# Attention with a third score bank and later transposes, and a delta-rule scan that takes q·k whole from TensorE

## The chip, the cores and the metric

The kernel runs on one core of one Trainium2 chip. What is measured is the device time of one execution in microseconds. One profiled execution gives the trace from which all rows here come.

## The reference, cut to what matters

Two transformer-like layers over x of 2048 rows and 512 columns. Layer 0 is causal attention with rotary positions (16 heads of 32) and a mixture of experts. Layer 1 is a gated delta-rule recurrence (16 heads of 128), which the kernel computes in chunks of 128 rows, and a ternary matrix product.

```python
# layer 0, attention
scores = jnp.einsum('bhqd,bhkd->bhqk', q, k) / math.sqrt(D)
scores = jnp.where(causal, scores, -jnp.inf)
attn = jax.nn.softmax(scores, axis=-1)
op = jnp.einsum('bhqk,bhkd->bhqd', attn, v)
...
# layer 1, the scan
def step(S, inp):
    qt, kt, vt, gt, bt = inp
    S = S * jnp.exp(gt)[..., :, None]
    u = (vt - jnp.einsum('bhk,bhkv->bhv', kt, S)) * bt[..., None]
    S = S + kt[..., None] * u[..., None, :]
    ot = jnp.einsum('bhk,bhkv->bhv', qt, S)
    return (S, ot)
```

In chunked form the output of a row needs, among other terms, the product of its own q and k (the decay cancels there): the diagonal of q times k, one number for each row and head.

## The kernel before

The kernel is a chain of phases, each with its own semaphores and a barrier at its end. The change touches two of them.

**phase_attention.** Work is cut into items: a pair of heads and a group g of 512 queries (g = 0 to 3, which is `i % NG`). There are 8 pairs and 4 groups, 32 items, in 4 turns of a loop with 8 items each. An item goes through four stages in four successive slots:

- Stage 0, `s`: TensorE computes scores with the queries on partitions, 8 (g + 1) products into the score banks psS, taken in turn (the last of a row block adds the causal mask by a second product), and VectorE takes the row maximum out of each bank. At the end `m_`, five small VectorE operations, splits the negated maxima into three bf16 parts.
- Stage 1, `mt`: TensorE turns the three parts onto rows (psM) and ScalarE copies them into q1, where they act as extra features, so that the second score product comes with the maximum already subtracted.
- Stage 2, `t` and `pv`: TensorE computes the scores again, now with keys on partitions (two products into one of two psT banks), ScalarE takes the exponential, GpSimd cuts the later keys of the diagonal blocks, and TensorE multiplies with the values, eight instructions for each `pv`, into psO.
- Stage 3, `ev` and `ot`: ScalarE copies psO to SBUF, TensorE transposes it (psX), and VectorE divides by the row sum.

A slot holds stage 0 of item i, 1 of item i − 1, 2 of item i − 2 and 3 of item i − 3. The order in a slot is written out once, in `slot`, and each engine takes its own part of it: first `ev` and `ot` of i − 3 and `mt` of i − 1, then scores and values interleaved by `merged`, which spreads each list evenly over the slot, weighted by LENGTH. Of PSUM's eight banks psS has two, psT two, psO two, psM and psX one each. SyncE's queue loads the data of a pair by 14 transfers (8 for q0 and k0, 4 for q1 and k1, 2 for the values), all counted on one semaphore, which the first score of a pair waits for; q1's transfers of the very first pair wait for `s_made`, the constants that VectorE makes. TensorE waits for s_made too. In the same queue stand the stores of zeros to a scratch tensor.

**phase_kda_scan.** A step handles 4 heads (G) of one chunk; there are 64 steps (16 chunks of 4). The steps are pipelined: prepare (a_...), solve (s_...), invert (b_...) and use (c_...) of four successive steps share a slot, in an order written out by hand in the table `AT`. In `a_start` GpSimd clears nm and then multiplies q and k elementwise into qk (L2190), VectorE makes kpq, and ScalarE copies k. In `a_diag` TensorE multiplies qk of each head with a column of ones (L2009, eight instructions for four heads, since FP32 products are two instructions each), which gives the sum over the head's 128 features as one column of psL[0], and VectorE spreads it over the unit matrix into nm (L2241). Seven `a_level` steps follow on TensorE and VectorE (L2020, L2253, L2257, L2259, L2268), and `a_end`, where VectorE multiplies nm with beta (L2275). GpSimd's queue goes on with the state's decay Sd (L2214) and the inversion of 16-row blocks (L2203, L2205), which waits for a transfer of the blocks.

Of the kernel before, what the change touches and what calls it, by code (L numbers as in the profile page):

```python
# [15 lines left out]
P = 128  # L16
# [421 lines left out]
def phase_attention(nc, A, K, o_all):  # L438
# [31 lines left out]
    with Phase() as ctx:  # L470
# [21 lines left out]
        psS = [ps("S0"), ps("S1")]  # L492
        psT = [ps("T0"), ps("T1")]
        psO = [ps("O0"), ps("O1")]
        psM, psX = ps("M"), ps("X")
        sem = lambda n: Signal(ctx, nc, "a_" + n).sem
        s_const, s_made, s_zero = sem("constants"), sem("constants_made"), sem("zeros_made")
        s_in = [sem(f"pair_loaded{i}") for i in range(2)]
        s_S, s_mx = Count(sem("scores"), lambda i: 8 * chunks(i)), Count(sem("score_max"), lambda i: 8 * chunks(i), 2)
# [19 lines left out]
        LENGTH = {"pv": 12, "t": 2}  # L519
# [8 lines left out]
        def slots(eng, items, chains):  # L528


            def slot(it, i, stages=(0, 1, 2, 3)):
                todo = [(i - 3, "ev"), (i - 3, "ot")] * (3 in stages) + [(i - 1, "mt")] * (1 in stages)
                todo += merged([(i, scores(i))] * (0 in stages) + [(i - 2, values(i - 2))] * (2 in stages))
# [31 lines left out]
        LOADS = 14 * 16  # L565

        @block.sync
        def _(sp):
            sp.dma_start(mraw[:, :], A["const_causal"]).then_inc(s_const, 16)

            def load(it, b, first=False):
                after(sp, K.idle, s_pv.sem, s_pv.of(it - 1, b * NG + NG - 1, 2 * KEYS(NG - 1) - 1))
                h = it * 4 + b * 2
                for to, parts, at, row in ((q0, Q0, 0, 0), (k0, K0, D, 0), (q1, Q1, 0, 1), (k1, K1, D, 1)):
                    if first and to is q1:
                        sp.wait_ge(s_made, 1)
                    for i, part in enumerate(parts):
                        heads = A["qk_scr"][part, bass.ds(h * D0 + at, 2 * D0), :].rearrange("(j d) t -> d j t", d=D0)
                        sp.dma_start(to[(row + i) * D0:(row + i + 1) * D0, b, :, :], heads).then_inc(s_in[b], 16)
                for j in range(2):  # L580
                    sp.dma_start(vx[:, b, :, j, 0:D0], A["v_scr"].rearrange("(n p) c -> p n c", p=P)[:, :, bass.ds((h + j) * D0, D0)]).then_inc(s_in[b], 16)
# [35 lines left out]
        def _(pe):  # L617
# [4 lines left out]
            def s(it, i, j, qb, c):  # L622
# [5 lines left out]
                pe.wait_ge(s_mx.sem, s_mx.of(it, i, n - 2))  # L628
                q = (4 * g + qb) * P
                last = c == chunks(i) - 1  # L630
                to = psS[n % 2]
# [5 lines left out]
            def mt(it, i):  # L637
                pe.wait_ge(s_mp.sem, s_mp.of(it, i))
                pe.wait_ge(s_mr.sem, s_mr.of(it, i - 1))
                for qb in range(4):  # L640
# [3 lines left out]
            def t(it, i, kb, j):  # L644
# [3 lines left out]
                if n == 0:  # L648
                    pe.wait_ge(s_mr.sem, s_mr.of(it, i))
                pe.wait_ge(s_ex.sem, s_ex.of(it, i, n - 2))  # L650
# [19 lines left out]
            def ot(it, i):  # L670
                pe.wait_ge(s_ev.sem, s_ev.of(it, i))
                pe.wait_ge(s_o.sem, s_o.of(it, i - 1))
                for qb in range(4):
# [31 lines left out]
        def _(dve):  # L705
# [15 lines left out]
            def s(it, i, j, qb, c):  # L721
                n = (j * 4 + qb) * chunks(i) + c
                dve.wait_ge(s_S.sem, s_S.of(it, i, n))
                dve.tensor_reduce(mx[:, i % 2, j * 4 + qb, c:c + 1], psS[n % 2][:, 0:keys(i, qb, c)], AX, ALU.max).then_inc(s_mx.sem, 1)  # L724
# [1097 lines left out]
def phase_kda_scan(nc, A, K):  # L1822
# [13 lines left out]
    with Phase() as ctx:  # L1836
# [5 lines left out]
        one = sb("one", [P, 1])  # L1842
        qk = sb("qk", [P, G, P])
# [42 lines left out]
        s_qk = S("qk_multiplied", 1)  # L1886
# [112 lines left out]
        def _(pe):  # L1999
# [4 lines left out]
            def a_diag(m, c, j):  # L2004
                pe.wait_ge(s_in[j].sem, c * 64 + 64)
                pe.wait_ge(s_kTc.sem, s_kTc.of(m - 1))
                pe.wait_ge(s_qk.sem, s_qk.of(m))
                for h in range(G):
                    ins = pe.matmul(psL[0][:, h, 0:1], qk[:, h, :], one[:, :], start=True, stop=True)  # L2009
# [166 lines left out]
        def _(pool):  # L2176
            for s in (s_zero, s_Sd, s_qk):
# [431 lines left out]
```

## Time and profile before

| | |
|---|---|
| time, median of 3 runs | 5112.23 us (5111.98 to 5116.05) |
| time of the profiled execution | 5117.66 us |
| its span, first to last instruction | 5115.9 us |
| mean granted TensorE clock | 0.954 of full |
| busy share of the span | TensorE 88%, VectorE 60%, ScalarE 37%, GpSimd 29% |
| attention, first score to last output | about 331 to 1246 us |
| scan, first transfer to last step | about 3188 to 5010 us |

The profile counts an engine as busy while an instruction of it runs; matmuls are pipelined, and their ends are modelled. Idle time of an engine that is not the bottleneck costs nothing. PE is TensorE, PEld its weight loads, DVE VectorE, ACT ScalarE, POOL GpSimd, SP SyncE. L12 is line 12 of the kernel.

### The profile page before, as it was taken

The page shows a single profiled execution, that of the slowest core. Times are in us where ns is not written, and L with a number is a line of the kernel's source. Part 1 is how long each engine was busy: PE and PEld are TensorE (multiplying, and loading weights), DVE is VectorE, ACT ScalarE, POOL GpSimd, SP SyncE. Part 2 cuts the span into 40 slices and gives each one's busy share as a digit, 9 for nine tenths or more (in the row PEclk, how much of TensorE's full clock was granted, in tenths as well). Part 3 has the DMA queues.
Part 4 walks back from the last instruction along what each step waited for, and adds up shares of the span by engine and source line. Part 5 has one row for each costly group of instructions (what it writes and reads, how often), then busy time and mean ns, then how long its engine had stood idle before and what let it go on. Part 6 is the DMA issues. An engine that isn't in the chain of part 4 may idle for free. (4 is left out here: it accounts for less than half of the span.)

```text
span 5115.9 us, 72563 instructions
## 1 busy us (share of the span) xinstructions
PE 4515.3 (88%) x20895; PEld 2683.9 (52%) x20963; DVE 3046.0 (60%) x5332; ACT 1885.8 (37%) x3553; POOL 1471.0 (29%) x2934
## 2 busy tenths in 40 slices
PE   8958888887689899988999997799999999999987
PEld 4522222232456444443444443677777777777773
DVE  4454444452411111237999998678777777778765
ACT  2223444443223200027888887122222222222222
POOL 0000000000211000004444444355545545545540
PEclk9879999999899999989999998699999999999998
DMA  4261313132422300003433434322323322323321
GB/s 173 74 167 30 96 30 96 30 112 80 147 81 66 132 25 25 17 5 96 116 115 112 119 115 119 114 79 80 84 75 81 86 76 80 85 75 80 86 56 50
DMA packets 728931, 429.92 MB, mean 84 GB/s; under 512 B 171633, under 2 KB 677105, under 8 KB 727217
## 3 DMA queue, kind: packets, MB, share of 16 engines
q1 hardware_dynamic: 562112, 322.04, 21.9%
q10 hardware_dynamic: 158400, 78.66, 5.4%
q0 software_dynamic: 8240, 27.01, 1.6%
q8 instruction: 92, 1.51, 0.1%
q14 instruction: 87, 0.70, 0.0%
HBM read 241.21 MB, written 186.38 MB: 84 GB/s over the span
## 5 line engine op out<-in xcount | busy, mean ns | idle before, releaser
L724 DVE TENSOR_REDUCE a_mx<-a_psS 128x1 f32<-128x512 f32 (+3 forms) x640 | 366.4, 607 | 404.3 <-PE a_psS L634 245.1
L1791 DVE SCALAR_TENSOR_TENSOR p_acc<-p_pre,p_cw,p_acc 128x512 f32<-128x512 f32 x576 | 559.5, 971 | 41.2 <-DVE p_acc L1789 1.4
L2020 PE MATMUL d_psL<-d_kpq,d_kx 128*128 128x128 f32 x3072 | 446.7, 290 | 76.6 <-DVE d_kx L2257 75.9
L2020 PEld LDWEIGHTS d_psL<-d_kpq,d_kx 128*128 128x128 f32 x3072 | 386.7, 197 | 114.8 <-issue 80.5
L695 ACT ACTIVATE a_pT<-a_psT 128x512 f32<-128x512 f32 (+3 forms) x640 | 321.3, 530 | 299.4 <-PE a_psT L655 294.0
L2253 DVE TENSOR_TENSOR d_kpq<-d_kpq,d_tot 128x512 f32<-128x512 f32 x384 | 274.9, 716 | 107.5 <-PE d_psL L2020 106.9
L612 POOL TENSOR_SCALAR_AFFINE_SELECT a_pT<-a_pT 128x128 f32<-128x128 f32 x256 | 73.5, 292 | 859.8 <-ACT a_pT L695 859.0
L2205 POOL TENSOR_TENSOR d_inv<-d_inv,d_tmp 32x14 f32<-32x14 f32 (+6 forms) x896 | 293.7, 328 | 70.2
L632 PE MATMUL a_psS<-a_k,a_q 128*128 128x512 bf16 (+3 forms) x607 | 211.8, 364 | 101.0 <-DVE a_mx L724 57.9
L2203 POOL TENSOR_TENSOR d_tmp<-d_inv,d_blk 32x14 f32<-32x14 f32 (+6 forms) x896 | 276.7, 309 | 70.1
L2131 ACT ACTIVATE d_nm<-d_psL 16x128 f32<-16x128 f32 (+2 forms) x448 | 153.4, 342 | 338.8 <-PE d_psL L2020 335.8
L668 PE MATMUL a_psO<-a_pT,a_vx 128*64 128x512 f32 (+3 forms) x1280 | 267.0, 540 | 0.0
L1371 DVE TENSOR_TENSOR x_at<-x_psU,x_sg 128x512 f32<-128x512 f32 x44 | 30.4, 691 | 380.0 <-PE x_psU L1320 380.0
L2268 DVE COPY_PREDICATED d_nm<-d_mT,d_psL 128x512 f32<-128x512 uint8 x256 | 253.8, 992 | 0.0
L654 PE MATMUL a_psT<-a_q,a_k 128*128 128x512 bf16 (+3 forms) x605 | 216.1, 358 | 39.9 <-ACT a_pT L695 34.4
L2106 PE MATMUL d_psY<-d_wo,d_yo 128*128 128x512 f32 x512 | 238.6, 609 | 3.4 <-DVE d_yo L2331 2.9
L2038 PE MATMUL d_psB<-d_Tm,d_nm 128*128 128x64 f32 x1536 | 205.0, 277 | 36.5 <-ACT d_TT L2145 31.8
L1654 PE MATMUL p_psk<-hk,p_w 128*128 128x512 f32 x512 | 231.7, 595 | 0.0
L655 PE MATMUL a_psT<-a_q,a_k 96*128 96x512 bf16 (+3 forms) x640 | 226.7, 355 | 4.5 <-issue 2.1
L1654 PE MATMUL p_psv<-hk,p_w 128*128 128x512 f32 x512 | 230.2, 592 | 0.0
L1654 PE MATMUL p_psq<-hk,p_w 128*128 128x512 f32 x512 | 230.2, 592 | 0.0
L2038 PEld LDWEIGHTS d_psB<-d_Tm,d_nm 128*128 128x128 f32 x1536 | 189.1, 194 | 47.0 <-issue 42.9
(327 smaller groups left out, 9005.0 us busy)
## 6 DMA issues: line engine op xcount, KB each, us to landing
kda_scr<-p_ob SPq DMA_DIRECT2D x320, 256.0 KB, 2.6
d_X<-kda_scr ACTq DMA_DIRECT2D x300, 256.0 KB, 3.9
xs_scr<-a_zeros SPq DMA_DIRECT2D x17, 2048.0 KB, 17.3
nb_scr<-d_nm SPq DMA_DIRECT2D x64, 256.0 KB, 2.3
d_Tm<-tm_scr SPq DMA_DIRECT2D x64, 256.0 KB, 3.0
d_TB<-tb_scr SPq DMA_DIRECT2D x64, 256.0 KB, 3.3
qk_scr<-q_parts SPq DMA_DIRECT2D x8, 1536.0 KB, 6.9
a_q<-qk_scr SPq DMA_DIRECT2D x48, 256.0 KB, 4.8
```

The source lines that it names most:

```text
L668: pe.matmul(psO[i % 2][64 * j:64 * j + 64, D - w:D], vx[:, b, kb, j, :], pT[:, n % NP, 0:w], start=(kb == 0), stop=(kb == KEYS(i) - 1)).th ...
L695: act.activation(pT[:, n % NP, 0:w], psT[j][:, 0:w], ACT.Exp, scale=SC).then_inc(s_ex.sem, 1)
L724: dve.tensor_reduce(mx[:, i % 2, j * 4 + qb, c:c + 1], psS[n % 2][:, 0:keys(i, qb, c)], AX, ALU.max).then_inc(s_mx.sem, 1)
L1654: ins = pe.matmul(psQ[t][:, :], w[:, b, IDX[t], k, :], K.hk[:, k, cols], start=(k == 0), stop=(k == KC - 1))
L1791: ins = dve.scalar_tensor_tensor(acc[:, j0, :], src, cw[:, j0, bass.ds(h, 1), j], acc[:, j0, :], ALU.mult, ALU.add)
L2020: ins = pe.matmul(psL[(l + 1) % 2][:, h, :], (kx[:, h, :] if l else X[:, j, 0, h, :]), rhs, start=True, stop=True)
L2038: ins = pe.matmul(psB[0][:, h, 0:HP], nm[:, j, h, 0, :], first(Tm[:, j % 2, h, :], i), start=True, stop=True)
L2106: ins = pe.matmul(flat, yo[:, h, :], wo[:, j * G + h, :], start=(j == 0 and h == 0), stop=(j == NQ - 1 and h == G - 1))
L2203: cp.done(pool.tensor_tensor(part, bc(inv[:, 0:n, n], 2, shape), bc(blk[:, n, n + 1:], 1, shape), ALU.mult))
L2205: ins = pool.tensor_tensor(inv[:, 0:n, n + 1:], inv[:, 0:n, n + 1:], part, ALU.subtract)
L2253: dve.tensor_tensor(view, view, bc(bc(old[:, :, 0], 1, [P, 2, G * n]), 3, [P, 2, G * n, s]), ALU.mult).then_inc(s_kp.sem, 1)
L2268: dve.copy_predicated(out, msk, dat).then_inc(s_Lc.sem, 1)
```

## The change

In attention: psS gets a third bank, and psM's is given up, the turned maxima and the transposed outputs now sharing psX, each with a wait for the reader of the other. `mt` moves from the head of the slot to one sixth of it, `ot` to five sixths, on all engines. The transfers of a pair are counted on two semaphores: the scores wait for q0 and k0 alone, the first second-scores of a pair for the rest. In the scan: GpSimd's product of q and k and the column of ones are gone. TensorE multiplies k and q of each head whole (128 moving columns in place of one), and VectorE multiplies the full bank with the unit matrix.

```diff
@@ phase_attention
-        psS = [ps("S0"), ps("S1")]
+        psS = [ps("S0"), ps("S1"), ps("S2")]
+        NS = len(psS)
...
-        psM, psX = ps("M"), ps("X")
+        psX = ps("X")
+        psM = psX
...
+        s_late = [sem(f"rests_and_values_loaded{i}") for i in range(2)]
...
-        LENGTH = {"pv": 12, "t": 2}
+        LENGTH = {"pv": 12, "t": 2, "rest_of_slot": 2, "most_of_slot": 2}
...
-                todo = [(i - 3, "ev"), (i - 3, "ot")] * (3 in stages) + [(i - 1, "mt")] * (1 in stages)
-                todo += merged([(i, scores(i))] * (0 in stages) + [(i - 2, values(i - 2))] * (2 in stages))
+                todo = [(i - 3, "ev")] * (3 in stages)
+                todo += merged([(i, scores(i))] * (0 in stages) + [(i - 2, values(i - 2))] * (2 in stages)
+                               + [(i - 1, [("mt",), ("rest_of_slot",)])] * (1 in stages) + [(i - 3, [("most_of_slot",), ("ot",)])] * (3 in stages))
...
-        LOADS = 14 * 16
+        LOADS = 8 * 16
+        LATE = 6 * 16
...
-                        sp.dma_start(to[(row + i) * D0:(row + i + 1) * D0, b, :, :], heads).then_inc(s_in[b], 16)
+                        sp.dma_start(to[(row + i) * D0:(row + i + 1) * D0, b, :, :], heads).then_inc((s_in if row == 0 else s_late)[b], 16)
...
@@ tensor, s: the wait ahead of a score
-                pe.wait_ge(s_mx.sem, s_mx.of(it, i, n - 2))
+                if n >= NS:
+                    pe.wait_ge(s_mx.sem, s_mx.of(it, i, n - NS))
+                elif not (isinstance(it, int) and it == 0 and i == 0):
+                    total = 8 * chunks(i - 1)
+                    pe.wait_ge(s_mx.sem, s_mx.of(it, i - 1, total - 1 - (total - 1 - n) % NS))
...
-                to = psS[n % 2]
+                to = psS[n % NS]
@@ tensor, mt
+                if not (isinstance(it, int) and it == 0 and i < 3):
+                    pe.wait_ge(s_o.sem, s_o.of(it, i - 3))
@@ tensor, t: ahead of the first
+                    if g == 0:
+                        pe.wait_ge(s_late[b], (it + i // PER) * LATE + LATE)
@@ tensor, ot
+                if not (isinstance(it, int) and it == TURNS - 1 and i + 2 >= PER):
+                    pe.wait_ge(s_mr.sem, s_mr.of(it, i + 2))
@@ phase_kda_scan, tensor, a_diag
-                pe.wait_ge(s_qk.sem, s_qk.of(m))
                 for h in range(G):
-                    ins = pe.matmul(psL[0][:, h, 0:1], qk[:, h, :], one[:, :], start=True, stop=True)
+                    ins = pe.matmul(psL[0][:, h, :], X[:, j, 0, h, :], X[:, j, 1, h, :], start=True, stop=True)
@@ gpsimd, a_start
-                after(pool, K.idle, s_in[j].sem, c * 64 + 64)
-                if not (isinstance(m, int) and m == 0):
-                    pool.wait_ge(s_L.sem, s_L.of(m * (NL + 1) - (NL + 1)))
-                pool.tensor_tensor(qk[:, :, :], X[:, j, 0, :, :], X[:, j, 1, :, :], ALU.mult).then_inc(s_qk.sem, 1)
@@ vector, a_diag
-                dve.tensor_tensor(nm[:, j, :, 1, :], bc(psL[0][:, :, 0], 2, [P, G, P]), bc(K.ident[:, :], 1, [P, G, P]), ALU.mult).then_inc(s_Lc.sem, 1)
+                dve.tensor_tensor(nm[:, j, :, 1, :], psL[0][:, :, :], bc(K.ident[:, :], 1, [P, G, P]), ALU.mult).then_inc(s_Lc.sem, 1)
```

## Rows read from the trace of the kernel before

**Rows 1.** Stretch, length; PE, PEld, DVE, ACT, POOL busy us (count); clock, DMA share, GB/s.

```profile
320.00:1255.00 935.00, 760.12 (x3644) 262.38 (x3712) 415.11 (x865) 371.59 (x705) 74.17 (x261) 0.96 0.26 70
3300.00:4900.00 1600.00, 1468.94 (x10420) 1230.31 (x10419) 1261.60 (x2370) 443.52 (x941) 808.02 (x1919) 0.99 0.30 80
```

**Rows 2.** Waits of TensorE in attention: us in total, times, longest.

```profile
PE a_psS L632 <- DVE a_mx L724: 57.9, 150, 1.0
PE a_psT L654 <- ACT a_pT L695: 34.4, 117, 0.6
PE a_psM L641 <- DVE a_mp L739: 18.7, 16, 1.9
PE a_psX L674 <- ACT a_oS L700: 17.2, 24, 0.9
```

**Rows 3.** Start of attention: start, duration, what; last is the page's landing time.

```profile
317.07 4.48 DVE L718 CAST a_k<-a_pick 32x4096 bf16<-32x4096 f32 x2
...
310.53 1.83 SPq L579 DMA_DIRECT2D a_k<-qk_scr  x4
...
331.36 0.26 PE L632 MATMUL a_psS<-a_k,a_q 128*128 128x128 bf16 x1 [38.08 <-DMA a_vx<-v_scr]
...
a_q<-qk_scr SPq DMA_DIRECT2D x48, 256.0 KB, 4.8
```

**Rows 4.** Four successive slots of attention, groups 2, 3, 0, 1; columns as in rows 1.

```profile
690.90:709.60 18.70, 13.68 (x75) 5.63 (x77) 15.15 (x33) 4.93 (x10) 2.29 (x8) 1.00 0.97 196
709.60:738.20 28.60, 22.67 (x110) 8.09 (x112) 20.46 (x40) 9.57 (x18) 2.29 (x8) 1.00 0.01 2
738.20:764.50 26.30, 22.83 (x115) 7.80 (x117) 5.33 (x15) 13.66 (x26) 2.31 (x8) 1.00 0.00 1
764.50:801.40 36.90, 33.32 (x157) 10.74 (x160) 10.79 (x22) 18.00 (x34) 2.30 (x8) 1.00 0.01 1
```

**Rows 5.** Two rows of TensorE at the head of a slot.

```profile
764.50 0.65 PE L674 MATMUL a_psX<-k_ident,a_oS 128*128 128x128 f32 x4 [0.88 <-ACT a_oS L700]
767.05 0.39 PE L654 MATMUL a_psT<-a_q,a_k 128*128 128x512 bf16 x1 [0.39 <-ACT a_pT L695]
```

**Rows 6.** Durations: a value block, VectorE behind one, and two forms.

```profile
793.88 1.94 PE L668 MATMUL a_psO<-a_pT,a_vx 128*64 128x512 f32 x8
...
812.75 1.84 DVE L724 TENSOR_REDUCE a_mx<-a_psS 128x1 f32<-128x128 f32 x4 [1.16 <-PE a_psS L634]
...
L688 ACT ACTIVATE a_q<-a_psM 6x1024 bf16<-6x1024 f32 x32 | 32.4, 1012 | 118.6 <-PE a_psM L641 118.6
L724 DVE TENSOR_REDUCE a_mx<-a_psS 128x1 f32<-128x512 f32 x448 | 294.2, 687 | 212.7 <-PE a_psS L632 148.1 <-PE a_psS L634 53.6 <-remote 9.3
```

**Rows 7.** TensorE within one period of the scan.

```profile
4014.64 1.06 PE L2092 MATMUL d_psU<-d_Ub,d_kxT 128*128 128x128 f32 x8
4015.54 1.00 PE L2048 MATMUL d_psB<-d_Y,d_TT 128*128 128x64 f32 x8
...
4021.36 3.67 PE L2106 MATMUL d_psY<-d_wo,d_yo 128*128 128x512 f32 x8
...
4026.33 1.05 PE L2009 MATMUL d_psL<-d_one,d_qk 128*128 128x1 f32 x8 [0.26 <-ACT d_kxT L2137]
4027.24 0.97 PE L2038 MATMUL d_psB<-d_Tm,d_nm 128*128 128x64 f32 x7
```

**Rows 8.** GpSimd, VectorE in that period; VectorE's product with beta (ns min/median/max).

```profile
4021.91 1.49 POOL L2190 TENSOR_TENSOR d_qk<-d_X 128x512 f32<-128x512 f32 x1
...
4026.11 0.41 DVE L2296 TENSOR_TENSOR d_TT<-d_TT,d_psB 64x256 f32<-64x256 f32 x1 [2.16 <-PE d_psB L2050]
...
L2275 DVE TENSOR_TENSOR d_nm<-d_nm,k_beta x64: 681/1420/1428, 3221.8 to 4951.6; 128x512 f32<-128x512 f32 x64
```

**Rows 9.** TensorE at the scan's start; GpSimd's product of q and k.

```profile
3197.82 1.84 PE L2009 MATMUL d_psL<-d_one,d_qk 128*128 128x1 f32 x8 [24.38 <-POOL d_qk L2190]
...
L2190 POOL TENSOR_TENSOR d_qk<-d_X x64: 1251/1492/2199, 3195.5 to 4922.5; 128x512 f32<-128x512 f32 x64
```

More of the change, by code:

```diff
@@ L578, in load @@
                         heads = A["qk_scr"][part, bass.ds(h * D0 + at, 2 * D0), :].rearrange("(j d) t -> d j t", d=D0)
-                        sp.dma_start(to[(row + i) * D0:(row + i + 1) * D0, b, :, :], heads).then_inc(s_in[b], 16)
+                        sp.dma_start(to[(row + i) * D0:(row + i + 1) * D0, b, :, :], heads).then_inc((s_in if row == 0 else s_late)[b], 16)
                 for j in range(2):
-                    sp.dma_start(vx[:, b, :, j, 0:D0], A["v_scr"].rearrange("(n p) c -> p n c", p=P)[:, :, bass.ds((h + j) * D0, D0)]).then_inc(s_in[b], 16)
+                    sp.dma_start(vx[:, b, :, j, 0:D0], A["v_scr"].rearrange("(n p) c -> p n c", p=P)[:, :, bass.ds((h + j) * D0, D0)]).then_inc(s_late[b], 16)
             def clear(i):
@@ L723, in s @@
                 dve.wait_ge(s_S.sem, s_S.of(it, i, n))
-                dve.tensor_reduce(mx[:, i % 2, j * 4 + qb, c:c + 1], psS[n % 2][:, 0:keys(i, qb, c)], AX, ALU.max).then_inc(s_mx.sem, 1)
+                dve.tensor_reduce(mx[:, i % 2, j * 4 + qb, c:c + 1], psS[n % NS][:, 0:keys(i, qb, c)], AX, ALU.max).then_inc(s_mx.sem, 1)
             def m_(it, i):
@@ L1841, in phase_kda_scan @@
         onw = sb("onw", [P, 1])
-        one = sb("one", [P, 1])
-        qk = sb("qk", [P, G, P])
         invT = sb("invT", [G * NBK, BS, BS])
@@ L1885, in phase_kda_scan @@
         s_Vp, s_V = S("v_turned", 1), S("v_turned_copied", 1)
-        s_qk = S("qk_multiplied", 1)
         s_zero, s_nm = S("n_cleared", 1), S("nm_scaled", 1)
@@ L2176, in _ @@
         def _(pool):
-            for s in (s_zero, s_Sd, s_qk):
+            for s in (s_zero, s_Sd):
                 s.start(pool)
@@ L2223, in _ @@
             dve.memset(TB0[:, :, :, :], 0.0).then_inc(s_iz.sem, 1)
-            dve.memset(one[:, :], 1.0)
             dve.memset(mean[:, :], 1.0 / D1)
```

## The prediction

> **What bounds the kernel now.** I first read the busy time of each engine in the two stages that the diff touches [rows 1]. Around attention TensorE is idle for 175 of 935 us; in the steady 1600 us of the scan it is idle for 131. No other engine is as busy in either, so TensorE's in-order queue nearly sets the pace, and what the change is worth is what it takes from that queue.
>
> Next, who TensorE waited for in attention [rows 2]. Four kinds carry nearly all of it: the score banks (VectorE's maxima) 57.9 us, the exponentials 34.4, the split maxima 18.7, the copied output 17.2. A fifth wait, for the first load, reaches back before the stage; it has its own rows [rows 3].
>
> Then a table slot by slot [rows 4]. A slot works on the scores of one item and the values of the item two before; its four lines are the four query groups. The slots of group 0 (26.3 us) and of group 1 (36.9) have VectorE busy for 5.3 and 10.8 us alone: TensorE sets them. The slots of group 2 (18.7) and group 3 (28.6) have VectorE busy for 15.2 and 20.5, TensorE for 13.7 and 22.7: both are loaded, and both stand idle in turn, since only two score banks lie between them. That pair takes 47.3 us with 35.6 of VectorE's work and 36.4 of TensorE's in it.
>
> **Attention, part by part.** All terms are gains unless I say otherwise.
>
> *Start.* VectorE ends its constants at 321.55 us (317.07 + 4.48), TensorE's first score starts at 331.36, released by the values' load [rows 3]. The first score reads q0 and k0 alone. The last of these eight loads is issued at 312.4 and lands 4.8 us later, at about 317; the constants end later, so they become the last thing waited for. The change gives 331.4 − 321.6 = 9.8, less about 0.2 for the release: **9.6 us**. The late loads land at 331 as before; they are wanted by the first values, one slot of scores and another behind the start, so that they should still be on time. If they were not, this term would go down to nothing and no further.
>
> *Split maxima.* The transposing products of the maxima stood at the head of a slot, right behind VectorE's five small operations. They move a sixth of a slot down; the shortest slot is 18.7 us [rows 4], so VectorE has over 3 us for what it is late by now (18.7 us in 16 waits, 1.2 each). I take the whole **18.7**; the low bound is 12, since in slots where VectorE is the bound its small operations still push the next maxima back.
>
> *Output.* TensorE's wait for ScalarE's copy of the output, 0.88 us at a boundary [rows 5], goes: the transposes are at five sixths of the next slot. But ScalarE still makes this copy ahead of the slot's first exponentials, and TensorE has only two banks of turned scores, so the third of them will wait instead. Bounds: 0 and 17.2; I take half, **8.6**.
>
> *Third score bank.* Eight value products hold TensorE for 1.94 us [rows 6], and VectorE has by then two banks of maxima, 0.69 us each, that is 1.4 us of work; it idles (1.16 us before the row at 812.75), and TensorE then waits for VectorE until the lag is made up. A third bank is 2.1 us of work, enough for a block. The pair of heavy slots can't go below VectorE's 35.6 us and the small gaps of its chain, or TensorE's 36.4 and its waits for exponentials; some 38. I expect 41 of the 47.3, some 6.3 us saved, of which the maxima and output terms above already hold about 2.2. That leaves 4.1 for each of eight pairs: **33 us**, 57% of the 57.9. Bounds: 15 (a quarter) and 57.9.
>
> *New waits.* The bank of the maxima is given up: both kinds of transposes now share one, each waiting for the other's reader. Between a sixth and five sixths lie at least 12 us, and the readers take 1.0 us (ScalarE [rows 6]) and about as much (VectorE's two small operations), so I cost these waits at nothing; behind them in TensorE's queue would be scores and values, and both other engines after that. ScalarE's copy of the maxima now lies among exponentials. TensorE's wait behind such a copy is 0.39 us now [rows 5], most of which plain exponentials would cost too; I charge 0.15 for each of 32 items, **5 us lost**; the far bound is 1.01 − 0.39 = 0.6 each, 19 lost.
>
> Sum for attention: 9.6 + 18.7 + 8.6 + 33 − 5 = 65.
>
> **The scan, part by part.** GpSimd loses one product of 1.49 us in each of 64 steps, TensorE's eight instructions get 128 moving columns in place of 1, and VectorE's masking product reads a bank instead of a repeated column.
>
> TensorE: the old group takes 0.91 us to the next group's start (4026.33 to 4027.24). A group of eight with 128 contiguous columns takes 0.90 (4014.64 to 4015.54) [rows 7]. The one column is as dear as 128, so the pace of these groups is not that of their columns; the weight loads in between are the same in both. Term: **0**; bounds −0.01 and +0.09 us a step (a tenth of the group, the spread that I allow for a neighbour that waits), 1 us gained to 6 lost. The rule of the Trainium skill (TensorE: Matmul & The Clock Gate, Back-to-back issue gap) speaks against the change: spacing grows with the moving columns, about 56 ns for 128 against a floor of about 25 for few. With the four passes of true FP32 (FP8 and Floating Point Precision) that would be 16 × 31 ns = 0.49 us a step, an estimate, 31 us over 64 steps. By that rule the sum would be 36; by the rows it is 67.
>
> GpSimd: TensorE waited for its product once in 64 steps, so it is off the path. What it delays is VectorE's product with beta, 1.42 us against 0.68 at its fastest [rows 8]: it ends where VectorE's next idle time begins, at 4023.95, and GpSimd's product at 4023.40. With that product gone the state's decay, GpSimd's next work, stands at its place and holds VectorE nearly as long; and VectorE then idles 2.16 us for TensorE anyway. Cost and gain: nothing; if the cover were gone, at most 0.7 us a step. The rule that the two engines take their shared port by turns, for a whole instruction (SBUF — State Buffer, shared port pair), fits that 1.42, and changes no term.
>
> First step: TensorE waited for GpSimd, whose product took 2.20 us there as its longest [rows 9]; the inputs had landed for it. This chain is paid in full, once: **2.2 us** gained. VectorE's masking product has 512 elements a partition as before, and it lies under that idle time: nothing.
>
> Sum: 65 + 2.2 = **about 68 us, rounded up for the scores' first three slots**, which have no values to cover a wait. The profiled execution took 5117.7 us (span 5115.9), so a like one would take 5050. The runs' median lies 5.4 us under it, so that I predict 5112.2 − 68 = **5044 us**.
>
> **Rivals.** What counts as a difference in this kernel is 0.2%, 10 us.
>
> *A. VectorE is the bound and the third bank buys nothing* (12%). For it: 15.2 of 18.7 us busy in group 2. Against: its idle gaps lie right at the value blocks. Gain 68 − 33 = 35: 5077.
>
> *B. All the named waits go* (10%). Gain 9.6 + 18.7 + 17.2 + 57.9 = 103, less a few exponentials: 5012. Against it: work of both engines in the heavy slots is nearly equal, and three banks don't couple them perfectly.
>
> *C. Columns cost* (5%). From rows: eight instructions of 512 columns take 3.67 us and eight of 128 take 1.06 [rows 7], so 0.85 ns for each column of one instruction; 127 more on eight of them would be 0.86 us a step, 55 us in all, if nothing else paced them: 5099. By the page's figures it is 5075. Against: the 1-column group already takes 0.91.
>
> *D. The shared bank turns into a ring* (3%). If TensorE reached the transposes while the other's reader still stood behind two exponentials, it would wait 1.0 + 1.1 = 2.1 us, twice in each of 32 slots: 134 lost against 68 gained, 5178. It decides from 68/32 = 2.1 us a slot on. Against: 12 us between the two places.
>
> *E. Almost nothing* (2%): the gaps only wander to the next wait, within 10 us.
>
> My forecast holds 68%. Its own range: low terms together but not all at once, gain 45 to 92, 5020 to 5067. The range for 8 in 10 takes in B's end and most of A: **5012 to 5076**. Faster by over 0.2%: 68 + 12 + 10 + 5 = 95%; within: 2%; slower: 3%.
>
> **What would show it.** First score at about 321.7. No wait of TensorE for the split maxima or for the copied output; small new ones for exponentials at the head of slots. Waits for VectorE's maxima down from 57.9 to about 25; the four slots near 25.5, 36, 17 and 24 us. In the scan the same period of about 27 us, the diagonal group at 0.9, GpSimd's share down by 95 us with no other change. The prediction is wrong if the heavy slots keep their length, if a wait on the shared bank appears, or if the diagonal group is near 1.4.

## The result, and the profile after

The changed kernel takes **4998.7 us** (median of 4 runs, 4992.0 to 4999.9) against 5114.1 for the kernel before on the same chip: ratio 0.977, 95% interval 0.9753 to 0.9787. That is 115 us gained where I forecast 68, and below my range's low end of 5012. The direction held, and so did the start, the first step and the shared bank. Two terms were sized too low, the order in the slot and the third bank, and one gain was not in the sum at all, the scan's. The profiled execution has a span of 4996.9 us against 5115.9, and the 119 us between them lie as follows (start of the first matmul of each phase, from the timelines):

| stretch | before | after | gained | forecast |
|---|---|---|---|---|
| up to the first score | 331.4 | 321.8 | 9.5 | 9.6 |
| first score to the next phase's first matmul | 924.9 | 830.4 | 94.5 | 55.4 |
| phases between attention and the scan's projections | 1062.5 | 1067.8 | −5.3 | 0 |
| the scan's projections | 841.3 | 841.5 | −0.2 | 0 |
| last projection to the first matmul of the scan | 37.8 | 35.4 | 2.4 | 2.2 |
| scan | 1818.9 | 1800.7 | 18.2 | 0 |

The third line is not the change: this stretch lay between 1060 and 1068 us in the profiled executions of the kernels here, whose code there is the same. The start varies too: in the profiled executions of the kernels of this document the first score starts at 331.0 to 334.9 us with one semaphore for all loads and at 318.5 to 325.6 with two.

The windows of the changed kernel: the two stages, then four successive slots of groups 2, 3, 0 and 1 (columns as in [rows 1]).

```profile
320.00:1152.00 832.00, 729.18 (x3645) 260.57 (x3712) 401.94 (x865) 369.56 (x705) 74.44 (x261) 0.98 0.29 79
3200.00:4800.00 1600.00, 1476.34 (x10546) 1231.33 (x10546) 1262.34 (x2401) 448.84 (x951) 728.97 (x1889) 1.00 0.31 81
643.20:656.40 13.20, 11.50 (x68) 4.95 (x70) 12.10 (x27) 4.82 (x11) 2.26 (x8) 1.00 0.93 201
656.40:680.90 24.50, 21.54 (x112) 8.22 (x112) 19.79 (x40) 9.59 (x19) 2.34 (x8) 1.00 0.25 43
680.90:707.10 26.20, 23.66 (x121) 8.48 (x124) 8.06 (x24) 13.62 (x26) 2.31 (x8) 1.00 0.00 1
707.10:743.00 35.90, 33.17 (x158) 10.77 (x159) 10.09 (x19) 17.91 (x34) 2.32 (x8) 1.00 0.00 1
```

Compare the first line with [rows 1]: not only are the gaps shorter, **TensorE's busy time itself has fallen from 760 to 729 us for the same instructions**. (The x3644 and x3645 are the matmuls that have a record, against x3712 weight loads: some 68 records are missing from either trace. Both busy times are too low by that, about equally; against a trace that has them all neither can be held, and the section on order and third bank uses two complete ones.) The heavy pair, groups 2 and 3, takes 37.7 us where it took 47.3 [rows 4]; I had expected 41 and called some 38 the least possible. Group 0 is unchanged and group 1 a microsecond shorter.

TensorE's waits in attention (total, times, longest):

```profile
PE a_psT L667 <- ACT a_pT L710: 33.8, 120, 0.4
PE a_psS L641 <- DVE a_k L733: 28.2, 1, 28.2
PE a_psS L641 <- DVE a_mx L739: 27.2, 74, 1.2
PE a_psT L668 <- issue: 15.3, 18, 6.5
```

Against [rows 2]: the waits for the split maxima (18.7) and for the copied output (17.2) are all but gone, down to 0.6 and 0.7. The one for VectorE's maxima went from 57.9 in 150 waits to 27.2 in 74, where I had forecast 25. The exponentials kept their 34. The line "issue" is nearly all at the two jumps of the loop (6.50 us at 556.22, 6.28 at 763.23); the kernel before stood there for 4.62 and 4.52 us.

The start, to read beside [rows 3] (VectorE's constants, then the first score and what released it):

```profile
317.29 4.48 DVE L733 CAST a_k<-a_pick 32x4096 bf16<-32x4096 f32 x2
...
321.83 0.29 PE L641 MATMUL a_psS<-a_k,a_q 128*128 128x128 bf16 x1 [28.24 <-DVE a_k L733]
```

TensorE in one period of the scan, beside [rows 7]; VectorE's product with beta (ns min/median/max) and the wait ahead of the diagonal group, beside [rows 8]; and the scan's first group, beside [rows 9]:

```profile
3915.57 1.13 PE L2020 MATMUL d_psL<-d_X 128*128 128x128 f32 x8 [0.17 <-ACT d_kxT L2148]
3916.53 1.00 PE L2049 MATMUL d_psB<-d_Tm,d_nm 128*128 128x64 f32 x8
...
L2281 DVE TENSOR_TENSOR d_nm<-d_nm,k_beta x64: 679/1191/1195, 3120.1 to 4831.0; 128x512 f32<-128x512 f32 x64
...
3096.98 2.04 PE L2020 MATMUL d_psL<-d_X 128*128 128x128 f32 x8 [21.96 <-DMA d_X<-kda_scr]
```

The diagonal group takes 0.96 us to the next group's start; with one column it was 0.91. That is a loss of 0.05 us a step, yet the scan is 18 us shorter. The kernel before shows one reason, at nine of the fifteen turns behind the first of its loop (a turn is four steps, 109 us). TensorE there, and the windows over the same stretch:

```profile
3616.28 1.05 PE L2009 MATMUL d_psL<-d_one,d_qk 128*128 128x1 f32 x8 [0.26 <-ACT d_kxT L2137]
3617.18 1.08 PE L2038 MATMUL d_psB<-d_Tm,d_nm 128*128 128x64 f32 x8
3618.73 1.90 PE L2020 MATMUL d_psL<-d_kpq,d_X 128*128 128x128 f32 x8 [0.46 <-DVE d_kpq L2236]
```
```profile
3616.00:3618.00 2.00, 1.74 (x17) 1.73 (x16) 2.00 (x4) 0.56 (x2) 0.00 (x0) 1.00 0.00 0
3618.00:3620.00 2.00, 1.54 (x10) 1.41 (x9) 1.53 (x3) 0.00 (x0) 0.00 (x0) 0.74 0.44 131
3620.00:3622.00 2.00, 2.00 (x11) 2.00 (x11) 1.33 (x4) 0.48 (x1) 0.00 (x0) 0.50 0.18 16
```

Behind the one-column group, one of 64 columns and an idle time of 0.46 us, TensorE is granted 0.50, its lower level of 1.2 GHz, and a group of eight takes 1.90 us instead of 1.17. Behind the first turn of the scan there are about 14 such groups. The changed kernel has none there; at the same place its idle time is longer, 0.58 us, and the clock stays at 1.00:

```profile
3512.45 1.17 PE L2031 MATMUL d_psL<-d_kpq,d_X 128*128 128x128 f32 x8 [0.58 <-DVE d_kpq L2242]
```
```profile
3512.00:3514.00 2.00, 1.55 (x13) 1.56 (x14) 1.59 (x4) 0.00 (x0) 0.00 (x0) 1.00 0.36 114
```

The scan's first turn runs at the lower level for much of its time in either kernel: the mean clock is 0.58 over 3197.8 to 3301 us before, 0.65 over 3097 to 3200 after.

The clock is not all. At four of the turns without a slow group TensorE of before waits 0.70 to 0.75 us for VectorE's d_R, as here; with the change one such wait is left, of 0.58 us:

```profile
4307.11 1.13 PE L2078 MATMUL d_psU<-d_R,d_TT 128*128 128x128 f32 x8 [0.74 <-DVE d_R L2302]
```

### The profile page after: what moved, and what is told of

It is laid out like the page before. It is cut to its first block and busy times, and to the rows that moved or that the text cites. A ratio compares the mean times of both kernels' runs of the same rounds, so it can differ in the third digit from the quotient of the medians.

```text
span 4996.9 us, 72418 instructions
## 1 busy us (share of the span) xinstructions
PE 4476.2 (90%) x20896; PEld 2665.6 (53%) x20963; DVE 3014.6 (60%) x5331; ACT 1884.7 (38%) x3553; POOL 1376.0 (28%) x2870
## 5 line engine op out<-in xcount | busy, mean ns | idle before, releaser
L2210 POOL TENSOR_TENSOR d_tmp<-d_inv,d_blk 32x14 f32<-32x14 f32 (+6 forms) x896 | 316.6, 353 | 70.2
L2212 POOL TENSOR_TENSOR d_inv<-d_inv,d_tmp 32x14 f32<-32x14 f32 (+6 forms) x896 | 268.9, 300 | 70.2
L2142 ACT ACTIVATE d_nm<-d_psL 16x128 f32<-16x128 f32 (+2 forms) x448 | 153.5, 343 | 331.4 <-PE d_psL L2031 328.4
L667 PE MATMUL a_psT<-a_q,a_k 128*128 128x512 bf16 (+3 forms) x614 | 216.6, 354 | 39.3 <-ACT a_pT L710 33.8
L641 PE MATMUL a_psS<-a_k,a_q 128*128 128x512 bf16 (+3 forms) x599 | 193.7, 354 | 57.6 <-DVE a_k L733 28.2
```

Source lines behind the costliest of these rows:

```text
L2210: cp.done(pool.tensor_tensor(part, bc(inv[:, 0:n, n], 2, shape), bc(blk[:, n, n + 1:], 1, shape), ALU.mult))
L2212: ins = pool.tensor_tensor(inv[:, 0:n, n + 1:], inv[:, 0:n, n + 1:], part, ALU.subtract)
```

## The experiments

The theory after this comparison: attention gained more because the order and the third bank help each other, and the scan gained because TensorE keeps its full clock. "Scan" below is the time from its first matmul to the start of its last output product; "attention" that from the first score to the next phase's first matmul; "slow groups" are the groups of eight behind the scan's first turn that ran at the lower level. Each is of one profiled execution. The runs stand in three sets, each on a chip of its own beside the kernel before, whose median was 5113.7 to 5115.8 us: times of different sets are compared by their ratios.

### The two halves of the change alone

**The scan's part alone.** The kernel before, with

```diff
-                pe.wait_ge(s_qk.sem, s_qk.of(m))
-                    ins = pe.matmul(psL[0][:, h, 0:1], qk[:, h, :], one[:, :], start=True, stop=True)
+                    ins = pe.matmul(psL[0][:, h, :], X[:, j, 0, h, :], X[:, j, 1, h, :], start=True, stop=True)
```

and without GpSimd's product; VectorE reads the full bank, as in the change.

> The kernel before with the scan's part of the change alone. The clock theory (TensorE's clock no longer falls at the scan's loop turns) and the GpSimd theory (its product held VectorE) both expect what the scan gained between the two traces: 20 us less than before, 5092 to 5096, with the granted clock at 1.00 in the steady scan and no stretch at 0.5 there.

Measured: 5099.8 us, ratio 0.9961 (0.9949 to 0.9974), 16 us gained where 20 were expected. Scan 1800.8, no slow group: the whole 18 us of the table.

**Attention's part alone**: the changed kernel with these lines the other way round.

> The kernel before with attention's part alone. If the two parts add up: 115 less 20 = 95 us less than before, about 5018; attention itself 104 us shorter, some 5 of it given back in the phase behind it. The scan still shows about eleven stretches at the half clock in 1600 us.

Measured: 5009.2 us, ratio 0.9785 (0.9769 to 0.9802), 9 us less than expected. Attention 829.3, scan 1818.9 with 14 slow groups, as before. Ratios multiply to 0.9747 against 0.977 for the whole: the halves are independent within their intervals, and the scan's 18 us belong to the scan's edit.

### Which edit of the scan gains

**128 equal columns of ones**, GpSimd's product and the wait for it kept:

```diff
-        one = sb("one", [P, 1])
+        one = sb("one", [P, P])
-                    ins = pe.matmul(psL[0][:, h, 0:1], qk[:, h, :], one[:, :], start=True, stop=True)
+                    ins = pe.matmul(psL[0][:, h, :], qk[:, h, :], one[:, :], start=True, stop=True)
```

> The kernel before, GpSimd's product kept, and the column of ones widened to 128 columns, so that TensorE's eight instructions have 128 moving columns and the same output column is read. Clock theory: nearly the whole gain of the scan comes, 15 to 18 us less than before, 5095 to 5098, granted clock 1.00. GpSimd theory: no gain, 5110 to 5116, stretches at the half clock remain.

Measured: 5104.4 us, ratio 0.9978 (0.9967 to 0.9988). Scan 1807.4, no slow group, mean granted clock 1.00. The same diagonal with 127 superfluous columns is 11.5 us faster than with one; I had expected 15 to 18. TensorE in one step, to read beside 3616.28 and its neighbours of the kernel before:

```profile
3614.21 1.15 PE L2009 MATMUL d_psL<-d_one,d_qk 128*128 128x128 f32 x8 [0.26 <-ACT d_kxT L2137]
3615.20 1.00 PE L2038 MATMUL d_psB<-d_Tm,d_nm 128*128 128x64 f32 x8
3616.66 1.17 PE L2020 MATMUL d_psL<-d_kpq,d_X 128*128 128x128 f32 x8 [0.46 <-DVE d_kpq L2236]
```

The idle time is the same, 0.46 us, and the group behind it takes 1.17 us, not 1.90. This pair also gives the price of the columns with all else equal: 0.99 against 0.91 us to the next group's start, 0.08 a step, 5 us in all. TensorE's busy time over the scan fell all the same, from 1639.0 to 1629.1 us. The waits of 0.70 to 0.75 us for d_R are gone here too, so that the 11.5 us are the clock's gain and theirs together, less the columns.

**No product by GpSimd**, still one column (this kernel leaves the product of q and k out: its diagonal is the sum of k):

```diff
-                pe.wait_ge(s_qk.sem, s_qk.of(m))
-                    ins = pe.matmul(psL[0][:, h, 0:1], qk[:, h, :], one[:, :], start=True, stop=True)
+                    ins = pe.matmul(psL[0][:, h, 0:1], X[:, j, 0, h, :], one[:, :], start=True, stop=True)
```

> The kernel before without GpSimd's product, TensorE multiplying k itself with the one column of ones (the diagonal is then the sum of k and not q times k; this part of the computation is changed). Clock theory: 2 us from the first step and little more, 5108 to 5112, stretches at the half clock remain. GpSimd theory: the whole 18 to 20 us, 5092 to 5096.

Measured: 5109.6 us, ratio 0.9989 (0.9979 to 0.9998). Scan 1817.6, with 26 slow groups instead of 14. Taking GpSimd's work away alone gains 1.3 us of scan, with more stretches at the lower level: what the product costs can't be read from this run. Windows over the steady scan, of the two kernels in the order of this section:

```profile
3303.00:4895.00 1592.00, 1463.39 (x10447) 1221.67 (x10445) 1264.25 (x2375) 444.96 (x942) 818.29 (x1927) 1.00 0.30 81
```
```profile
3294.00:4896.00 1602.00, 1476.35 (x10448) 1239.52 (x10446) 1252.14 (x2376) 444.02 (x942) 709.89 (x1862) 0.99 0.30 80
```

The second has 13 us more of busy TensorE for as many instructions: that is the half clock, seen in the busy time and not in any wait.

### What the other 6.6 us are

From 128 columns of ones to the whole product the scan still fell from 1807.4 to 1800.8. In between a wait left TensorE's queue (the idle time ahead of the diagonal group fell from 0.23 to 0.15 us a step, in the lists of waits from 12.7 to 6.9), and GpSimd lost a product of 1.49 us a step. Two kernels tell these apart, both the scan's part alone with one thing put back.

**One more wait, long satisfied, in TensorE's queue:**

```diff
             def a_diag(m, c, j):
                 pe.wait_ge(s_in[j].sem, c * 64 + 64)
                 pe.wait_ge(s_kTc.sem, s_kTc.of(m - 1))
+                pe.wait_ge(s_zero.sem, s_zero.of(m))
```

> The kernel before with the whole product of q and k in the scan (as the run with the scan's part alone, 5099.8 us, scan of 1800.8 us), and in the diagonal group one more wait in TensorE's queue, on the clearing of the identity half that GpSimd finished long before. Theory A (the 6.6 us between 1807.4 and 1800.8 us of scan are the queue time of the wait that the change removed, some 0.09 us a step over 64 steps): the idle time ahead of the diagonal group goes back from 6.9 to about 12.7 us in all, the scan to 1806 to 1808 us, the time to about 5106. Rival B (they come from GpSimd's product, which holds the path elsewhere): the scan stays at 1801 us, the idle time at 6.9 us, the time at 5100.

Measured: 5097.9 us, ratio 0.9968 (0.9954 to 0.9982). Scan 1799.7. TensorE's waits in the steady scan:

```profile
PE d_psL L2017 <- DVE d_kx L2249: 45.2, 102, 0.6
...
PE d_psL L2006 <- ACT d_kxT L2134: 12.7, 54, 0.3
```

The idle time ahead of the group came back to 0.23 us a step, as theory A says, and the scan did not lengthen: a wait costs TensorE's queue some 0.1 us, and the wait for VectorE's d_kx shrank, from 49.4 to 45.2. Theory A fell.

**GpSimd's product kept, for nobody:**

```diff
                 pool.memset(nm[:, j, :, 0, :], 0.0).then_inc(s_zero.sem, 1)
+                after(pool, K.idle, s_in[j].sem, c * 64 + 64)
+                pool.wait_ge(s_qk.sem, s_qk.of(m - 1))
+                pool.tensor_tensor(qk[:, :, :], X[:, j, 0, :, :], X[:, j, 1, :, :], ALU.mult).then_inc(s_qk.sem, 1)
```

> The kernel before with the whole product of q and k in the scan, and GpSimd still makes its elementwise product of 1.49 us a step, which no engine waits for and nobody reads. Theory A (the removed wait in TensorE's queue is what gave the 6.6 us): scan 1801 us, idle time ahead of the diagonal group 6.9 us, time about 5100. Rival B (GpSimd's time or its use of SBUF beside VectorE gave them): the scan goes to about 1807 us, VectorE's product of beta (1.20 us) goes back to 1.42 us, time about 5106. If the price of the beta product moves back and the scan does not, that product's 0.22 us are off the path.

Measured: 5104.7 us, ratio 0.9978 (0.9967 to 0.9989). Scan 1807.0. VectorE's product with beta, and TensorE's wait ahead of the diagonal group:

```profile
L2271 DVE TENSOR_TENSOR d_nm<-d_nm,k_beta x64: 678/1423/1431, 3222.2 to 4938.0; 128x512 f32<-128x512 f32 x64
```
```profile
PE d_psL L2007 <- ACT d_kxT L2135: 7.0, 41, 0.2
```

Rival B held on the totals: the product alone, read by nobody, stretches the beta product from 1.19 back to 1.42 us and the scan by 6 us. The scans without it are 1799.7 to 1802.6 us in seven kernels, with it (at 128 columns) 1807.0 and 1807.4. These are single executions; the medians, 5104.7 against 5097.9 and 5099.8, point the same way, but their intervals overlap. The rule of the Trainium skill (SBUF — State Buffer, Who interferes with whom), by which a VectorE instruction with two inputs in SBUF and a GpSimd instruction that reads SBUF contend for one port, is one that the 1.42 against 1.19 agree with.

The stretch itself doesn't reach TensorE: behind it VectorE's idle time ahead of d_TT fell from 108.3 to 97.9 us in 45 waits, just what the beta product took more. What does reach it shows at three turns:

```profile
3752.88 0.95 DVE L2255 TENSOR_TENSOR d_tot<-d_X 128x256 f32<-128x256 f32 x1
3755.93 1.13 PE L2076 MATMUL d_psU<-d_R,d_TT 128*128 128x128 f32 x8 [0.74 <-DVE d_R L2298]
```

There GpSimd's first operation on the blocks (L2196, 0.72 us from 3752.83), which starts when their transfer lands, meets VectorE's L2255. This takes 0.95 us where it mostly takes 0.42, d_R comes late, and TensorE waits 0.58 to 0.76 us. The scan's part alone has none of these. They are the same waits as in the kernel before, and 2.1 of the 6 us; in all 3 lie in the turns behind the first. The rest, mostly in the first turn, I can't tell from what varies there between kernels.

Turn by turn the match with the columns of ones is poor. A typical turn takes 108.2 us in the scan's part alone and with the spare wait, 108.3 with the idle product, and 108.55 with the columns of ones, which have both the product and a wait for it, and none of the waits for d_R. That the product alone makes the 6.6 us is therefore not shown; a kernel with the product and the wait both put back was not run.

### The early first score

The changed kernel with all 14 loads on one semaphore, as before:

```diff
-        LOADS = 8 * 16
+        LOADS = 14 * 16
-                        sp.dma_start(to[(row + i) * D0:(row + i + 1) * D0, b, :, :], heads).then_inc((s_in if row == 0 else s_late)[b], 16)
+                        sp.dma_start(to[(row + i) * D0:(row + i + 1) * D0, b, :, :], heads).then_inc(s_in[b], 16)
```

TensorE's wait for the late loads goes with them.

> The changed kernel with all 14 loads of a pair on one semaphore again. By the trace the first score comes 9.5 us later, at about 331, and the kernel takes 9 to 10 us more than the changed one (4999): 5008. If the loads had hidden later work too, or had slowed the first slots' clock, more than that.

Measured: 5005.1 us, ratio 0.9783 (0.9767 to 0.9799), 6 us above the changed kernel, with overlapping intervals. Attention 830.6. Its first score waits for the values again:

```profile
334.85 0.26 PE L641 MATMUL a_psS<-a_k,a_q 128*128 128x128 bf16 x1 [38.27 <-DMA a_vx<-v_scr]
```

### Order and third bank, each without the other

**New order, two score banks**, and the bank that this frees given back to the maxima (so that none is shared):

```diff
-        psS = [ps("S0"), ps("S1"), ps("S2")]
+        psS = [ps("S0"), ps("S1")]
-        psX = ps("X")
-        psM = psX
+        psM, psX = ps("M"), ps("X")
```

> The changed kernel with two score banks and a bank of its own for the turned maxima: the new order in the slot and the early scores stay. Theory by waits: the third bank is worth the fall in TensorE's wait for VectorE's maxima, 58 to 27, so 31 us more than the changed kernel, 5030. Theory of my prediction's table: 33, the same. A rival: the gaps in front of matmuls that are shorter than what the list of waits shows count too, and the bank is worth 45 or more, 5044 upwards.

Measured: 5051.6 us, ratio 0.9874 (0.9858 to 0.9891). Attention 887.0, 56.6 more than in the changed kernel: the rival held. Its windows over attention and two of TensorE's waits:

```profile
325.00:1213.00 888.00, 760.44 (x3714) 261.31 (x3715) 411.62 (x868) 369.35 (x705) 74.08 (x261) 0.97 0.27 74
```
```profile
PE a_psS L640 <- DVE a_mx L738: 64.9, 155, 1.2
PE a_psT L666 <- ACT a_pT L709: 31.8, 112, 0.4
```

This trace has a record of every matmul (the window's x3714 against x3715), and so has the one of the run before, which is the changed kernel but for the late loads' semaphore and whose attention is as long (830.6 against 830.4). So these two can be held against each other:

```profile
334.00:1166.00 832.00, 744.38 (x3715) 261.88 (x3716) 401.05 (x867) 369.59 (x705) 74.41 (x261) 0.98 0.28 77
PE a_psS L641 <- DVE a_mx L737: 23.3, 77, 1.2
```

From two banks to three TensorE's idle time within attention fell by 40 us (126.9 to 86.8), nearly all of it waits for maxima (64.9 to 23.3), and its busy time by 16 (760.0 to 743.9).

**Old order, three score banks**, both kinds of transposes at the head of the slot on the shared bank, and the two waits on it set to that order:

```diff
-                todo = [(i - 3, "ev")] * (3 in stages)
-                todo += merged([(i, scores(i))] * (0 in stages) + [(i - 2, values(i - 2))] * (2 in stages)
-                               + [(i - 1, [("mt",), ("rest_of_slot",)])] * (1 in stages) + [(i - 3, [("most_of_slot",), ("ot",)])] * (3 in stages))
+                todo = [(i - 3, "ev"), (i - 3, "ot")] * (3 in stages) + [(i - 1, "mt")] * (1 in stages)
+                todo += merged([(i, scores(i))] * (0 in stages) + [(i - 2, values(i - 2))] * (2 in stages))
```

> The changed kernel with both transposes back at the head of the slot (outputs first, then maxima, which must wait for VectorE's reading of the shared bank). Three banks and the early scores stay. The order removed 18 + 16 us of named waits, and with the shared bank each of 32 slots now waits about 1 us more for VectorE's two operations: 35 to 65 us more than the changed kernel, 5034 to 5064. A rival: the order is worth little, since the exponentials wait instead, as half of my prediction's output term says: under 25 more.

Measured: 5104.9 us, ratio 0.9979 (0.9969 to 0.9989). Attention 939.5, *longer* than before. The theory went up to 5064, its rival to 5024. Its waits, the head of one slot, and the windows over that head:

```profile
PE a_psX L651 <- DVE m_big L762: 54.4, 30, 4.7
PE a_psT L666 <- ACT a_pT L709: 29.5, 102, 0.6
PE a_psX L688 <- ACT a_oS L714: 19.2, 24, 1.0
PE a_psS L640 <- DVE a_mx L738: 16.9, 72, 0.4
```
```profile
701.31 0.59 PE L651 MATMUL a_psX<-a_idb,a_mp 128*6 128x128 bf16 x4 [2.80 <-DVE m_big L762]
701.83 0.61 PE L666 MATMUL a_psT<-a_q,a_k 128*128 128x512 bf16 x1
```
```profile
698.00:701.00 3.00, 0.51 (x4) 0.27 (x3) 2.26 (x9) 0.00 (x0) 0.00 (x0) 0.85 0.56 88
701.00:704.00 3.00, 2.69 (x10) 1.09 (x11) 0.93 (x2) 1.61 (x2) 0.00 (x0) 0.50 0.01 3
704.00:707.00 3.00, 3.00 (x10) 1.21 (x9) 1.45 (x4) 1.38 (x3) 0.00 (x0) 0.51 0.00 0
707.00:710.00 3.00, 2.89 (x14) 0.93 (x12) 1.88 (x4) 2.70 (x5) 0.00 (x0) 1.00 0.00 0
```

With three banks TensorE runs further ahead of VectorE, so at the head of the slot it stands 2.80 us where it stood 1.2 us on average [rows 2]. Not all of it is for the maxima: VectorE ends its five operations on them at 700.21, and from there to 701.25 TensorE waits for L762, VectorE's division of the outputs, which reads the shared bank. Then TensorE runs at 0.50 for over 5 us. The mean clock over this attention is 0.92, its busy time 789 us. Attention's length in the four combinations:

| | two banks | three banks |
|---|---|---|
| old order | 924.9 (before) | 939.5 |
| new order | 887.0 | 830.4 (changed) |

The old order's three banks include the shared bank's wait in the old place, about 1 us in each slot, so that −14.6 is not the bank's own effect alone. What three score banks give in the old order with a bank for each transpose no run shows; that would be nine banks, and PSUM has eight. In the new order the bank gives 56.6; the order gives 37.9 with two banks and 109 with three, the shared bank's waits included.

### The loop jumps

**Attention's loop of three turns written out on all four compute engines:**

```diff
-            with eng.Fori(0, TURNS - 1) as it:
+            for it in range(TURNS - 1):
```

> The changed kernel with attention's loop of three passes written out on the compute engines. TensorE stands idle 6.5 and 6.3 us at the two jumps back, and runs some 4.5 us at the half clock behind each. If the jump causes it: 12.8 idle and about 4 of slow clock less, 4983. If the cause is a wait on another engine or the fetching of instructions that straight code needs as well: within 5 of the changed kernel, 4994 to 5004.

Measured: 4995.6 us, ratio 0.9766 (0.975 to 0.9783), no difference from the changed kernel. Attention fell from 830.4 to 800.3, more than the 17 us expected of the jumps, but the scan rose to 1829.1, with 13 slow groups. TensorE behind one of the loop's turns of the scan:

```profile
3398.95 1.15 PE L2020 MATMUL d_psL<-d_X 128*128 128x128 f32 x8 [1.91 <-issue]
...
3402.08 0.47 PE L2049 MATMUL d_psB<-d_Tm,d_nm 128*128 128x64 f32 x1 [1.22 <-issue]
3402.35 2.02 PE L2031 MATMUL d_psL<-d_kpq,d_X 128*128 128x128 f32 x8
```

TensorE waits for nothing named, and then its clock is down. The scan's code is the same and only its place in the program moved. So the next two wrote the loop out on a part of the engines.

**On TensorE alone** (`turn_of` holds the loop's body; only TensorE has the value products `pv` among its items):

```diff
-            with eng.Fori(0, TURNS - 1) as it:
+            if "pv" in items:
+                for it in range(TURNS - 1):
+                    turn_of(it)
+            else:
+                with eng.Fori(0, TURNS - 1) as it:
+                    turn_of(it)
```

> The changed kernel with attention's loop of three turns written out on TensorE alone; ScalarE, VectorE and GpSimd keep their loops. Theory A (TensorE's idle stretches of 6.3 to 6.5 us at the two loop jumps and its waits against registers cost the 25 to 30 us that attention lost with all four engines written out; the 28 us that the scan then lost come from where TensorE's own loop of the scan lies in its code): attention 805 to 815 us, scan about 1829 us with half-clock groups, time about 4998. Rival B (the scan's loss comes from the other engines' code): attention gets 12 to 25 us shorter and the scan stays at 1801 us, time 4975 to 4988.

Measured: 5018.7 us, ratio 0.9815 (0.9798 to 0.9831). Attention 824.8, scan 1827.2, with 11 slow groups. The idle time at TensorE's jumps is gone, but its wait for the maxima grew from 27.2 to 37.0, with 4.7 as its longest: it waits for VectorE's jump in place of its own (VectorE stands still for 3.56 us there). Theory A was right on where the scan's loss comes from, and wrong on attention's gain, 6 us and not 15 to 25: its time was 20 too low.

**On ScalarE, VectorE and GpSimd, not on TensorE** (the same with `not in`):

> The changed kernel with attention's loop written out on ScalarE, VectorE and GpSimd, while TensorE keeps its loop. Theory A (TensorE's code lies where it lay, so the scan keeps its 1801 us): attention gains 0 to 15 us, time 4983 to 4999. Rival B (the scan's loss of 28 us comes from another engine's code): scan about 1829 us, time 5012 to 5027.

Measured: **4982.2 us** (4975.5 to 4988.9), ratio 0.9747 (0.973 to 0.9763), the lowest of all: every run lies below every run of the changed kernel, though that one ran on another chip and the intervals of the ratios overlap a little. Attention 816.4, scan 1802.4 without a slow group. TensorE's waits in attention:

```profile
PE a_psT L674 <- ACT a_pT L717: 23.6, 93, 0.4
PE a_psS L648 <- DVE a_mx L746: 23.0, 63, 1.2
PE a_psT L675 <- issue: 15.6, 18, 6.6
```

Exponentials and maxima come sooner (33.8 to 23.6, 27.2 to 23.0), and what changed for these engines, beside their jumps, is that they wait against constants in place of a register's value. Theory A held here, and with the two runs before it, the scan's loss follows TensorE's own code. What happens at that place in the code stays open.

## Why the prediction was wrong

**Start, 9.6.** Right: 9.5 in the two profiles. The closeness is partly luck, since the first score's start varies by 4 to 7 us among kernels with the same start; on average the two ways of loading lie 10 us apart. One semaphore again costs 6 us in the medians, whose intervals overlap.

**Split maxima 18.7, output 8.6, ScalarE's copy −5: 22.3 together.** Mis-sized: the order alone is worth 37.9 us (924.9 to 887.0), close to the whole of the two waits, 35.9. I halved the output's term because "the third of them will wait instead", and charged 5 for copies among exponentials. Neither was paid: TensorE's wait for exponentials was 34.4, and is 31.8 with the order alone. ScalarE is busy for 370 of 888 us, and absorbs both.

**Third bank, 33.** This step failed most, though its mechanism was right: the stretch fell by 56.6 us from two banks to three in the new order. Two things were mis-sized. I forecast 33 us of waits saved and 25 left, and by the two complete traces they fell by 41.6, from 64.9 to 23.3. And TensorE's busy time fell by 16, 760.0 to 743.9, which I had put at nothing: I took busy time as fixed work, and built the "some 38" on it. It isn't. These two rows of the changed kernel show one reason, in a dense stretch:

```profile
691.01 0.38 PE L667 MATMUL a_psT<-a_q,a_k 128*128 128x512 bf16 x1
691.23 0.38 PE L668 MATMUL a_psT<-a_q,a_k 96*128 96x512 bf16 x1
```

Each reads 0.38 us but they start 0.22 apart; only the last one ahead of a gap counts as busy for the whole 0.38. With 78 gaps fewer (155 to 77) at 0.16 each this is 12 us, an estimate. The other reason is the clock: mean 0.97 over attention with two banks, 0.98 with three, 0.92 in the old order with three. What each gave of the 16 us no run separates. In my slot table the same error appears as VectorE's 15.15 us in an 18.70 us slot, which fell to 12.10 in 13.20: a window between two marks holds what engines happen to do there, not what a slot needs. Rival A, which rested on that 15.15, was far off; rival B, that all the named waits go, came nearest, and yet the maxima's didn't all go.

**The bank shared by the transposes: nothing.** Right where the change put them: waits of 0.6 and 0.7 us in all. Rival D did not happen. In the old order, with both transposes at the head, TensorE's wait there was 54.4 us, for the maxima and the shared bank together.

**Scan, TensorE: 0.** This step failed too. The price of the group was right within its bounds: 0.91 to 0.96 us with the change, 0.91 to 0.99 with the wait kept, 5 us over 64 steps. The spacings of single matmuls that the Trainium skill gives (TensorE: Matmul & The Clock Gate, Back-to-back issue gap) made it about 31 us, an estimate; rival C from rows said 55. Neither came: the trace says 0.08 us a step against 0.49. The same section says that in a stream of weight loads and matmuls both set the spacing, which the rows bear out better. What I missed is that the one column cost clock: [rows 1] give 0.99 over the scan of before, and I had not asked where the missing hundredth was. It was some 14 groups at half clock; with the four waits for d_R, and less the columns' price, it is worth 11.5 us (1818.9 to 1807.4 by widening the column alone). Why the clock falls behind one column and not behind 128, at the same idle time of 0.46 us, no run shows.

**Scan, GpSimd: nothing.** Half right. The product with beta behaved as told, still held by the state's decay (1.42 to 1.19), and the wait for GpSimd was off the path. The cover, VectorE's idle 2.16 us, hid the beta product's stretch, as told. But with the product kept for nobody the scan was 6 us longer by another way, of which the trace shows 2: at three turns GpSimd's later operations meet VectorE's.

**First step, 2.2.** Right: 2.4.

**Rounding up for the first three slots, and the range.** The three misses had one sign: 15.6 us for the order, 23.6 for the third bank, 18.2 for the scan. I priced named idle time alone, so even the rival that let all of it go stood at 103, and no term of mine could reach 115: neither TensorE's busy time in attention (16 us for the bank) nor the scan's 18 was in any case.

## What to carry to other kernels

Where the bounding engine's mean granted clock is below 1.00 in a stretch, find the windows at 0.50 and what stood before them: there a removed gap can give back more than its own length, and the profile's busy time is no floor. Count the matmuls before you hold two busy times against each other. Two ways of loosening the same pair of engines can be worth little alone and much together (here −15, the shared bank's waits in it, and 38; together 94), so price them in combination: where a deeper buffer lets one engine run ahead, look at the next place where it must meet the other. Work that nobody waits for may still slow a neighbour, or move what comes behind it in its queue.

## What the hardware did that I had not expected

- A group of eight FP32 matmuls with one moving column is only 0.08 us shorter than with 128 (0.91 against 0.99), and behind it, a group of 64 columns and an idle time of 0.46 us the granted clock was 0.50 at nine turns; with 128 columns the same idle time, and one of 0.58, left it at 1.00.
- A satisfied wait in TensorE's queue showed as 0.1 us of idle time (0.23 against 0.15 us a step) and cost nothing in the end.
- A jump of attention's loop stood TensorE still for 6.3 to 6.5 us in the changed kernel, for 4.5 to 4.6 in the one before. The same code of the scan took 26.5 us more (1827.2 against 1800.7) when only TensorE's program ahead of it had grown.
